# Score matmuls of an attention kernel: masks as 64x64 blocks, the maximum's matmuls placed between the score matmuls, a new order of the last pieces

### What does this kernel compute?

```python
def layer0(x, ctx, cond):                    # x 4x1024x256, ctx 4x77x256, cond 4x256
    xq, xkv = ada_ln(x, cond, Wss_q), ada_ln(ctx, cond, Wss_kv)
    q, (k, v) = heads(xq @ Wq + bq), heads(xkv @ Wkv + bkv)
    return x + attn(q, k, v, None) @ Wp + bp

def layer1(x, cond, ctx):
    sh1, sc1, g1, shx, scx, gx, sh2, sc2, g2 = split(cond @ adaLN_W + adaLN_b, 9)
    h = ln(x, norm1_w) * (1 + sc1) + sh1
    q, k, v = heads(h @ qkv_W)               # rotary embedding on each half of 512 rows
    x = x + g1 * (attn(rope(q), rope(k), v, attn_mask) @ attn_out_W)
    h = ln(x, normc_w) * (1 + scx) + shx
    x = x + gx * (attn(heads(h @ cq_W), heads(ctx @ ck_W), heads(ctx @ cv_W), cond_kv_mask) @ co_W)
    h = ln(x, norm2_w) * (1 + sc2) + sh2
    return x + g2 * (gelu(h @ mlp_W1 + mlp_b1) @ mlp_W2 + mlp_b2)

def attn(q, k, v, mask):
    s = einsum('bqhd,bkhd->bhqk', q, k) / sqrt(16)
    return einsum('bhqk,bkhd->bqhd', softmax(where(mask, s, -inf)), v)
```

### What does the change do?

The mask of the maximum pass was one matmul of 128x128 for each group i and tile t, ahead of the scores of that t. Now it is two matmuls of 64x64 for each, with the identity as the stationary operand and the mask, in its natural layout, as the moving one; odd groups use a copy with its halves swapped, which is made by two DMAs. The masks of both t come first, then the scores of both. In the second pass the four score matmuls and the four of the maximum are put in a mixed order. The context's values have 17 columns for each head and not 32. A half's first `Down` waits for each of its last two `Up` pieces only where it reads them. A norm's turn goes to the front of the list of work. In the tail the statistics and centering of the last norms come ahead of what is left, and a norm's turn stands ahead of the `Down` pieces of the half before it. The first warm-up matmuls write another bank.

```diff
-        va_ctx = sb("va_ctx", [P, B, 2, NH, 2 * HD])
+        va_ctx = sb("va_ctx", [P, B, 2, NH, HD + 1])
+        mask_nat = sb("mask_nat", [P, T, P], BF16)
+        mask_nat_swapped = sb("mask_nat_swapped", [P, T, P], BF16)
...
 
-        mask_bias_1 = area(27136, 512, BF16).rearrange("p (t k) -> p t k", t=T)
...
             load_weight(sp, w_out[:], "attn_out_W", w_loaded["out"])
             sp.wait_ge(mask_step.sem, 2)
+            for half in range(2):
+                load(sp, mask_nat_swapped[H * half:H * half + H], mask_nat[H - H * half:P - H * half], mask_copied)
...
             load(sp, x_in[:, 2], a["x"][2].rearrange("(t p) d -> p t d", p=P), x_more[2])
@@ -1045,6 +1049,7 @@
                     pe.wait_ge(k_ready.sem, self.b + 1)
                     if self.b == 0:
                         wait_evicted(pe, mask_turn)
+                        pe.wait_ge(mask_copied.sem, 32)
...
                 width, bank = 2 * self.keys, self.max_bank(k)
                 for t in range(2):
+                    if self.own:
+                        tile = 4 * self.u + 2 * h + t
+                        for i in range(GROUPS):
+                            mask = mask_nat_swapped if i % 2 else mask_nat
+                            for half in range(2):
+                                rows = slice(H * half, H * half + H)
+                                to = H - H * half if i % 2 else H * half
+                                nc.tensor.matmul(ps[to:to + H, i, t * width:(t + 1) * width], ident_bf[rows, rows],
+                                                 mask[rows, tile:tile + 1, :].to_broadcast([H, 2, P]), start=t == 0,
+                                                 stop=False)
+                for t in range(2):
                     at = (2 * h + t) * P
-                    if self.own:
-                        of = slice(self.u * HALF + at, self.u * HALF + at + P)
-                        for i in range(GROUPS):
-                            nc.tensor.matmul(ps[:, bank + i, t * width:(t + 1) * width], mask_one[:, of],
-                                             ident_bf[:].rearrange("p (o k) -> p o k", o=1).to_broadcast([P, 2, P]),
-                                             start=True, stop=False)
                     for i in range(GROUPS):
                         rows = slice(32 * i, 32 * i + 32)
                         last = nc.tensor.matmul(ps[:, bank + i, t * width:(t + 1) * width], self.q[rows, m, at:at + P],
                                                 self.key_rows(rows, m).rearrange("p s k -> p (s k)"),
-                                                start=not self.own, stop=True)
+                                                start=not self.own, stop=t == 1 or not self.own)
...
                                              .to_broadcast([H, 2, Q]), start=True, stop=False)
                 for s in range(2):
-                    for i in range(GROUPS):
-                        rows = slice(32 * i, 32 * i + 32)
-                        nc.tensor.matmul(ps[0:self.keys, i, s * Q:(s + 1) * Q], self.key_rows(rows, m)[:, s, :],
-                                         self.q[rows, m, cols], start=not self.own, stop=False)
-                    for i in range(GROUPS):
-                        rows = slice(32 * i, 32 * i + 32)
-                        last = nc.tensor.matmul(ps[0:self.keys, i, s * Q:(s + 1) * Q],
-                                                pick_max[rows, 2 * m + s, 0:self.keys], rows_1[rows, self.n % 2, cols],
-                                                start=False, stop=s == 1 or not self.own)
+                    self.keyed(pe, m, s, 0, cols, first=True)
+                    self.less_max(pe, m, s, 2, cols, first=True)
+                    self.less_max(pe, m, s, 3, cols, first=True)
+                    self.keyed(pe, m, s, 1, cols, first=True)
+                    self.less_max(pe, m, s, 0, cols, first=False)
+                    self.keyed(pe, m, s, 2, cols, first=False)
+                    self.less_max(pe, m, s, 1, cols, first=False)
+                    last = self.keyed(pe, m, s, 3, cols, first=False)
                 last.then_inc(keyed_ready.sem, 1)
+
+            def keyed(self, pe, m, s, i, cols, first):
+                rows = slice(32 * i, 32 * i + 32)
+                return nc.tensor.matmul(ps[0:self.keys, i, s * Q:(s + 1) * Q], self.key_rows(rows, m)[:, s, :],
+                                        self.q[rows, m, cols], start=first and not self.own,
+                                        stop=not first and (s == 1 or not self.own))
+
+            def less_max(self, pe, m, s, i, cols, first):
+                rows = slice(32 * i, 32 * i + 32)
+                return nc.tensor.matmul(ps[0:self.keys, i, s * Q:(s + 1) * Q], pick_max[rows, 2 * m + s, 0:self.keys],
+                                        rows_1[rows, self.n % 2, cols], start=first and not self.own,
+                                        stop=not first and (s == 1 or not self.own))
...
                         pe.wait_ge(cleared.sem, 1)
+                to = 2 * HD if self.own else HD + 1
                 for s in range(2):
                     for j in range(GROUPS):
-                        last = nc.tensor.matmul(ps[32 * j:32 * j + 32, 4, s * Q:(s + 1) * Q],
+                        last = nc.tensor.matmul(ps[32 * j:32 * j + to, 4, s * Q:(s + 1) * Q],
                                                 self.value(8 * m + 2 * j + s), weights_e[0:self.keys, o % 2, j, s, :],
...
             def dve(self, dve):
-                nc.vector.tensor_scalar(mask_bias_1, mask_bytes[:, :, bass.ds(first_tile * P, P)], 1.0, -MASKED,
+                nc.vector.tensor_scalar(mask_nat[:], mask_bytes[:, :, bass.ds(first_tile * P, P)], 1.0, -MASKED,
                                         ALU.subtract, ALU.mult).then_inc(mask_step.sem, 1)
...
@@ -1815,10 +1837,11 @@
                 self.unit = take()
                 if self.t == 0:
                     wait_evicted(pe, gate_rows_of[self.norm.b][2])
-                    for up in self.ups:
-                        wait_evicted(pe, up)
+                    wait_evicted(pe, self.ups[5])
                 wait_free(pe, self.unit)
                 for f in range(FF // P):
+                    if self.t == 0 and f > 5:
+                        wait_evicted(pe, self.ups[f])
                     last = nc.tensor.matmul(bank_of(self.unit)[:, 0:D], hidden_1[:, f, self.t * P:(self.t + 1) * P],
                                             w_gated[:, 2 * C + f, :], start=(f == 0), stop=(f == FF // P - 1))
                 last.then_inc(filled[self.unit[0]].sem, 1)
...
                 ups[b, u] = [Up(norm, f) for f in range(FF // P)]
-                downs[b, u] = [Down(norm, ups[b, u][6:8], t) for t in range(4)]
...
         work, coming, stats_at, center_at = [], list(halves), None, None
-        for n in range(N + 1):
+        for n in range(N):
...
                             isinstance(piece, Up) for piece in work):
-                        work[len(work) - 1:len(work) - 1] = pieces[:1]
+                        work[0:0] = pieces[:1]
                         work += pieces[1:]
                         coming.pop(0)
                         stats_at = center_at = None
-                while work and (n == N or filled_with(here) < wanted(n, at)):
+                while work and filled_with(here) < wanted(n, at):
                     here.append(work.pop(0))
-        assert not work and not coming
+        still_up = [i for i, piece in enumerate(work) if isinstance(piece, Up)]
+        to_come = [] if not still_up else work[:still_up[-1] + 1]
+        work = work[len(to_come):]
+        last_pieces = plan[N][0]
+        if stats_at is None or center_at is None:
+            last_pieces += [coming[0][1].stats] * (stats_at is None) + [coming[0][1].center]
+        for _, norm, pieces in coming[1:]:
+            last_pieces += [norm.stats, norm.center]
+        last_pieces += to_come
+        for _, norm, pieces in coming:
+            last_pieces += pieces[:1] + work
+            first_down = next(i for i, piece in enumerate(pieces) if isinstance(piece, Down))
+            last_pieces += pieces[1:first_down - 1]
+            work = pieces[first_down - 1:]
+        last_pieces += work
...
                         nc.tensor.matmul(ps[:, bank, :], rows_1[:, 0, 0:P], rows_1[:, 0, :], start=True, stop=True)
                 pe.wait_ge(warm.sem, 1)
-                warm_up(8)
+                warm_up(8, bank=4)
```

More of the change, by code:

```diff
@@ L217, in build @@
         mean_step = signal("mean_step")
+        mask_copied = signal("mask_copied")
         const_loaded = signal("const_loaded")
@@ L1716, in pe @@
                     cols = slice(t * P, (t + 1) * P)
-                    last = nc.tensor.transpose(one[:, cols], mask_bias_1[:, t, :], ident_bf[:])
+                    last = nc.tensor.transpose(one[:, cols], mask_nat[:, t, :], ident_bf[:])
```

(4 more changed lines are left out.)

### What does the profiler show before the change?

How to read it: one execution, slowest core, us unless ns; L and a number is a source line. 1 busy time by engine, 2 the same in 40 slices (tenths; PEclk the granted TensorE clock), 3 DMA queues, 4 the chain that set the end, 5 groups by cost and what they waited for, 6 DMA issues and landing times.

```text
span 980.7 us, 18800 instructions
## 1 busy us (share of the span) xinstructions
PE 892.6 (91%) x7939; PEld 531.4 (54%) x7940; DVE 583.5 (59%) x1216; ACT 419.1 (43%) x523; POOL 146.1 (15%) x267
## 2 busy tenths in 40 slices
PE   7799999787988899999989999999998999988976
PEld 5466555444554455655654556655654556646635
DVE  5657686747767774565785864567645766650110
ACT  2323332223442454376235684376324684471220
POOL 3311111111111021011130210011200101010010
PEclk7979999999999999999999999999999999999989
DMA  8520000000000000000010000000000000000000
GB/s 287 195 85 2 1 2 2 1 1 2 1 2 2 1 1 1 23 22 2 1 44 2 1 2 1 22 2 1 1 23 1 1 2 1 23 1 22 1 22 25
DMA packets 15388, 20.35 MB, mean 21 GB/s; under 512 B 856, under 2 KB 13378, under 8 KB 15298
## 3 DMA queue, kind: packets, MB, share of 16 engines
q1 hardware_dynamic: 15199, 19.05, 5.9%
q10 hardware_dynamic: 99, 0.03, 0.0%
HBM read 14.88 MB, written 4.19 MB: 19 GB/s over the span
## 4 chain that ended last, share of the span: by engine, by line
PE 75%; DVE 12%; ACT 6%; issue 2%; POOL 0%; DVEq 0%; ACTq 0%
PE ps L1822 12%; PE ps L1801 10%; PE ps L1122 9%; PE ps L1065 8%; PE ps L1213 8%; PE ps L1349 8%; PE ps L1157 8%; DVE neg_max L1080 5%; ACT arena L1138 4%; PE ps L1060 3%; PE ps L1126 2%; PE ps L1318 2%; PE ps L1116 2%; DVE tile_max L1260 1%; DVE arena L1287 1%
## 5 line engine op out<-in xcount | busy, mean ns | idle before, releaser
L1080 DVE TENSOR_REDUCE neg_max<-ps 128x16 f32<-128x1232 f32 (+1 forms) x96 | 165.2, 1722 | 94.9 <-PE ps L1065 94.3
L1138 ACT ACTIVATE arena<-ps 77x1024 f32<-77x1024 f32 (+1 forms) x128 | 123.8, 1018 | 183.9 <-PE ps L1126 183.7
L1167 DVE STREAM_TRANSPOSE arena<-ps 128x512 f32<-128x512 f32 x96 | 68.4, 712 | 107.9 <-PE ps L1157 107.7
L1801 PE MATMUL ps<-arena,w 128*128 128x512 f32 x256 | 123.9, 617 | 7.8 <-ACT arena L1329 7.5
L1822 PE MATMUL ps<-w_gated,arena 128*128 128x256 f32 x512 | 115.7, 382 | 5.0 <-ACT arena L1807 5.0
L1822 PEld LDWEIGHTS ps<-w_gated,arena 128*128 128x128 f32 x512 | 95.7, 190 | 25.1 <-issue 11.1
L1138 ACT ACTIVATE arena<-ps,key_bias 77x1024 f32<-77x1024 f32 x64 | 67.5, 1104 | 80.4 <-PE ps L1126 80.3
L1122 PE MATMUL ps<-arena,k_ctx_all 32*77 32x256 f32 x1024 | 82.3, 408 | 12.1 <-DVE neg_max L1080 11.6
L1329 ACT ACTIVATE arena<-ps,affine 128x512 f32<-128x512 f32 x64 | 46.2, 774 | 91.1 <-PE ps L1318 81.1
L1801 PEld LDWEIGHTS ps<-arena,w 128*128 128x128 f32 x256 | 46.5, 195 | 56.9 <-issue 49.3
L1830 DVE TENSOR_TENSOR arena<-arena,ps 128x256 f32<-128x256 f32 x32 | 13.5, 421 | 104.5 <-PE ps L1822 101.6
(11 more groups left out here) (158 smaller groups left out, 1250.8 us busy)
## 6 DMA issues: line engine op xcount, KB each, us to landing
out<-arena SPq DMA_DIRECT2D x8, 512.0 KB, 2.9
arena<-in_x SPq DMA_DIRECT2D x4, 512.0 KB, 4.0
arena<-in_x SPq DMA_DIRECT2D x2, 1024.0 KB, 7.2
w<-in_mlp_W SPq DMA_DIRECT2D x2, 1024.0 KB, 10.9
w_gated<-in_adaLN_W SPq DMA_DIRECT2D x1, 1536.0 KB, 12.1
arena<-in_mask SPq DMA_DIRECT2D x1, 1024.0 KB, 11.0
arena<-in_adaLN_W SPq DMA_DIRECT2D x1, 768.0 KB, 13.0
w_qkv<-in_qkv_W SPq DMA_DIRECT2D x1, 768.0 KB, 7.8
```

The costliest lines, as they stand in the source:

```text
L1080: nc.vector.tensor_reduce(peaks[:, self.n % 2, h, :, :, 2 * m:2 * m + 2], ps[:, bank:bank + GROUPS, 0:4 * self.keys].rearrange("p i (t s k ...
L1138: nc.scalar.activation(weights_e[0:self.keys, o % 2, 2 * pair:2 * pair + 2] .rearrange("p i s q -> p (i s q)"), ps[0:self.keys, 2 * pair:2 ...
L1167: nc.vector.transpose(out_t[:, o % 2], ps[:, 4, :]).then_inc(out_read.sem, 1)
L1801: last = nc.tensor.matmul(bank_of(self.unit), w_1[:, c, self.f * P:(self.f + 1) * P], xT_mlp[:, c, :], start=(c == 0), stop=(c == C - 1))
```

### How fast was the old version?

| | |
|---|---|
| time, median of 3 runs (lowest, highest) | 984.06 us (978.62, 984.52) |
| profiled execution: its own time, its span | 983.02 us, 980.7 us |
| mean granted TensorE clock | 0.967 |
| TensorE matmuls busy | 892.6 us, 91% |
| VectorE, ScalarE, GpSimd busy | 583.5, 419.1, 146.1 us |
| TensorE busy, 100 to 300 us | 175.2 of 200 us |
| TensorE busy, 300 to 880 us | 550.3 of 580 us, granted clock 0.98 to 1.00 |
| TensorE busy, 880 to 981 us | 82.8 of 101 us, granted clock 0.96, 0.89 and 0.94 in its three stretches |
| chain of work that ended last: TensorE, VectorE, ScalarE | 75%, 12%, 6% |

### What did the forecast say?

TensorE was taken to bound the kernel, its matmuls busy for 892.6 of 980.7 us. The sum was 984 - 14 (masks) - 12 (tail and waits) - 3 (mixed order and narrower values) = 955 us, range 940 to 971.

### Faster or slower?

Run time went down by 3.2%.

The changed kernel takes 950.58 us (median of 6 runs, 948.27 to 952.29), the kernel before 983.52 us (median of 6). The ratio is 0.9675, with a 95% interval of 0.9653 to 0.9696: 33 us faster, inside the forecast range. The profiled execution took 949.77 us.

A forecast was written before the change was run, and what follows sets the result against it.

The forecast's parts named there:

- Masks: Maximum pass: 64x64 mask matmuls cut a step from 1.21 to about 0.65 us, some 18 us less, 14 at the end.
- The loss between stream and end: Stretch from 100 to 300 us: TensorE also waits for others, so of some 18 us only 14 reach the end.
- Tail and waits: Last pieces and a half's first Down: idle time of TensorE goes and the clock partly returns, 12 us less.
- The terms that were named: Tail and waits: idle 5.6 us at the last norm, 1.6 a half before, 3.5 of 5.0 in waits, clock 2.
- Mixed order: Second pass: some 0.05 us can be hidden in each of 192 places, against longer step ends; 2 us less.
- Narrower values: Context's values with fewer columns for each head: may give another 1 us.
- The feared opposite: Second pass: later row groups wait, 0.85 not 0.60 us in 192 places, 48 us more; chance of slower 0.06.

### Why was the prediction right, and which of its terms were off?

The forecast was 955 us, by a sum of 14 us for the maximum pass's masks, 12 us for the order of the last pieces (the tail) and the waits of a half's first `Down`, 2 us for the mixed order of the second pass and 1 us for narrower values. Measured was 950.58 us against 983.52, a ratio of 0.9675 (0.9653 to 0.9696).

**The main cause is that TensorE, which was the limit, has shorter mask and score steps (15.7 us) and no longer stands idle between the last pieces (10.5 us).** With the old mask matmuls put back alone, the kernel took 966.27 us, so the masks are worth 15.7 us. With the old order of the pieces put back alone it took 961.05 us, so the order is worth 10.5 us. With the old waits of the first `Down` put back alone it took 954.76 us, so the waits are worth 4.2 us. With the old order of the second pass's matmuls put back alone it took 949.89 us, so that is worth nothing. The four make 29.7 of 32.9 us (10.5, 15.7 and 4.2 less 0.7).

The profiled executions say the same without the chance of the start, which moved kernels that are alike up to 100 us by -4.9 to 1.6 us. The last of VectorE's reductions of the maximum comes 18.1 us earlier than before; with the old mask alone it comes 15.6 us later than in the changed kernel (the start left out), and two of the old waits ahead of it had been 1.0 and 1.1 us. The part behind it is 15.1 us shorter; with the old order of the pieces alone it was 11.9 us longer, and three old waits in it had been 1.0 us each. That makes some 32.5 of the 33.2 us between the two spans. For a single part the two accounts differ by up to 1.4 us.

**Masks: 14 us forecast, 15.7 measured; right in mechanism, but half of it was not seen.** The prediction counted only the mask's own matmuls, from 1.21 us a step down to about 0.65. Their busy time did go from 38.9 to 20.8 us, which is that 0.65. It left out that all masks now come before all scores: the busy time of the 512 score matmuls fell from 45.7 to 38.1 us though they are the same. With 64x64 masks that alternate with the scores of each tile, the kernel took 957.95 us. So of the 15.7 us the form gives 8.3 and the order of the masks 7.4. A step took 2.36 us before, 1.97 us with new masks that alternate, 1.64 us after. In the timeline, groups of four 64x64 matmuls follow each other at 0.11 us, but the first matmul of 32 rows starts 0.20 us after the last 64x64 ones, and a run of 16 scores takes 1.08 us where two runs of 8 take 0.64 each. So a change from masks to scores costs about 0.1 us (0.20 less 0.11) and a second run of scores about 0.2 (1.28 less 1.08); the changed order has one less of each, which is nearly all of the 0.33 us between 1.97 and 1.64. The Trainium skill, TensorEngine Tiling (Array Packing), section Tiling Modes, says that a change of the tiling mode, though not of the tile, drains the engine; the trace agrees, with 0.20 us against 0.11.

**The loss between stream and end: the size about right, the reason wrong.** The prediction took 4 us off because TensorE waits for others in the stretch from 100 to 300 us. That 14 us came near 15.7 is partly luck: the shorter scores were left out of the gain, and what the clock took was left out of the loss. Where nothing disturbed them, 12 steps moved by 0.65 us each, so 32 could give 20.8 us; at the steps 15.6 arrived. The 5.2 us is lost at three places, around 175, 312 and 503 us, the last two outside that stretch. At the first place TensorE's wait didn't grow: it is 2.06 us long with the old mask and with the new. What differs is the clock. From 155 to 200, 295 to 325 and 490 to 520 us the granted clock was 0.89 in each in the changed kernel and 0.96, 0.94 and 0.94 in the one with the old mask; an estimate from these shares and lengths is 6 us of full clock less. In windows of 5 us the changed kernel shows (from:to, length, busy (instructions), granted clock, DMA share, GB/s)

```profile
501.00:506.00 5.00, 4.32 (x44) 0.65 0.00 0
506.00:511.00 5.00, 5.00 (x46) 0.66 0.02 3
```

and the one with the old mask, at about the same work,

```profile
509.00:514.00 5.00, 4.33 (x44) 0.66 0.00 0
514.00:519.00 5.00, 5.00 (x42) 1.00 0.01 3
```

In the 5 us ahead of these TensorE was busy for 2.81 us in the changed kernel and 3.16 us with the old mask, which has more to do there. The clock of the changed kernel stayed at the lower of its two levels, 1.2 and not 2.4 GHz, for about twice as long. That the lower share is what made it longer is read from this pair, and was tested only from the other side, by more work. This is the timeline of the changed kernel in the first self-attention slot. After 2.06 us of idle time ahead of 173.56 us the 16 matmuls of the values need 1.91 us, where the same shapes took 1.06 us at 167.02:

```profile
167.02 1.06 PE L1179 MATMUL ps<-arena,va_ctx 77*17 77x256 f32 x16
...
173.56 0.30 PE L1068 MATMUL ps<-mask_nat,ident_bf 64*64 64x256 bf16 x2 [2.06 <-ACT arena L1159]
...
175.50 1.91 PE L1179 MATMUL ps<-arena,va_ctx 77*17 77x256 f32 x16
```

With 34 matmuls without use put into four such gaps, the granted clock of the three stretches rose from 0.89 to 1.00, 7.1 us came back across them, and the kernel took 940.60 us. That is more than 5.2 us, as the clock had fallen in the kernel with the old mask too. It is the strongest evidence that the clock, and not VectorE's or ScalarE's pace, took the missing part. The Trainium skill, TensorE: Matmul & The Clock Gate, section What's actually happening, describes the gate as throttled by default and released by activity; the trace agrees, with 1.00 against 0.89 once the gaps were filled.

**Tail and waits: 12 us forecast, 14.7 us measured (10.5 and 4.2).** The reading held: 5.6 us of idle time ahead of and behind the last norm's turn went, 1.48 us at the turn of the half before (1.6 had been counted), and the 32 matmuls behind the last turn went from 16.16 to 13.73 us, 2.4 us where 2 had been counted for the clock. With the old order back the 32 took 16.92 us, at a granted clock of 0.54 from 915 to 925 us, where the changed kernel has 1.00. The terms that were named, 5.6, 1.6, 3.5 and 2, add up to 12.7 us and were put at 12. The waits were counted at 3.5 us of 5.0; put back alone, they show 3.6 us of idle time in four places. The 4.2 us of that kernel's time is of the same size, but in its trace 3.8 of 4.5 us were there before its first `Down`, so the idle time is the surer measure.

**Mixed order: 2 us forecast, nothing measured.** The step that failed was that some 0.05 us could be hidden in each of 192 places. The values' matmuls start 1.25 us after the first score in both kernels, and with the old order put back alone too. Four float32 scores ran side by side already, and each row group still has two float32 instructions and one bf16 to stream, in any order; that this is the reason is a reading of the rows. The feared opposite, 48 us for row groups that wait for each other, didn't occur either.

**Narrower values: 1 us forecast, nothing seen.** Their 1024 matmuls were busy for 70.6 us before and 70.8 us after. This part wasn't run alone.

### What carries over to other kernels?

Put small matmuls of one shape together before those of another; here that alone was worth about as much (0.33 us a step) as the smaller form of the mask (0.39). Matmuls on four row groups that already started together gained nothing from a mixed order. When TensorE's work is cut in a stage where it also waits, look at the granted clock there: here some 5 of 21 us went into a lower clock, and matmuls without use in the waits gave it back.

### What did the hardware show that I had not expected?

The granted clock fell behind idle times of TensorE of only 2 to 3 us: 2.06 us ahead of 173.56 us, 2.50 us ahead of 310.54 us, 2.87 us ahead of 501.68 us. It didn't fall behind each of that length: around one of 2.24 us ahead of 268.04 us it stayed at full rate. At these three places the lower clock lasted for some 7 us (0.65 and 0.66 in the windows from 501 to 511 us), and work that had nothing to do with the gap paid for it. A kernel with more to do on its limiting engine was 10 us faster, and 7.1 us of that came across the three places whose gaps were filled.
